# Two decoder layers on 8 cores: in units 3 to 6 of the first attention ScalarE writes the mask into the scores' bank, and the last q head is turned halfway through the output product

## The diff under test

For units 3 to 6 (LAID) the product of identity and mask goes. ScalarE copies the mask, broadcast over the four heads, into the unit's bank two iterations' steps ahead, and the score products add to it. So the turned key can no longer pass through that bank: it takes the first quarter of ps_t, the first three q heads take the other three, ScalarE copies these four in one go, and the last q head is turned into ps_t halfway through the output product and copied by itself, after output_hi in ScalarE's list.

```diff
+    LAID = (3, 4, 5, 6)
...
         def turn_qk(m):
+            if m in LAID:
+                pe.wait_ge(roped, m)
+                pe.wait_ge(qkT_done, m)
+                pe.transpose(ps_t[:, 0:P], qk[:, GQ:GQ + HD], ident[:, :])
+                for h in range(REP - 1):
+                    last = pe.transpose(ps_t[:, (h + 1) * P:(h + 2) * P], qk[:, h * HD:(h + 1) * HD], ident[:, :])
+                last.then_inc(four_turned, 1)
+                return
...
+        def turn_last(m):
+            pe.wait_ge(four_kept, LAID.index(m) + 1)
+            pe.transpose(ps_t[:, 0:P], qk[:, GQ - HD:GQ], ident[:, :]).then_inc(tq_done, 1)
+
         def scores(m):
             pe.wait_ge(qkT_done, m + 1)
             s = ps_s[m % 2]
-
-            pe.matmul(s[:, :], ident_r[:, :], mask_r[:, :, :].rearrange("p h k -> p (h k)"), start=True, stop=False,
-                      skip_group_check=True)
+            if m in LAID:
+                pe.wait_ge(mask_laid, LAID.index(m) + 1)
+            else:
+                pe.matmul(s[:, :], ident_r[:, :], mask_r[:, :, :].rearrange("p h k -> p (h k)"), start=True, stop=False,
+                          skip_group_check=True)
...
             for h in range(REP):
+                if h == REP // 2 and halfway:
+                    halfway()
...
-                project_out(m - 2)
+                project_out(m - 2, halfway=(lambda: turn_last(m + 1)) if m + 1 in LAID else None)
...
+        def copy_four(m):
+            act.wait_ge(four_turned, LAID.index(m) + 1)
+            act.wait_ge(scores_done, m - 1)
+            act.activation(qkT[:, m % 2, 0:GQ], ps_t[:, :], ACT.Copy).then_inc(four_kept, 1)
+
+        def copy_last(m):
+            act.wait_ge(tq_done, m + 1)
+            act.activation(qkT[:, m % 2, GQ:GQ + HD], ps_t[:, 0:P], ACT.Copy).then_inc(qkT_done, 1)
+
+        def lay_mask(m):
+
+            act.wait_ge(exp_done, m - 1)
+            act.activation(ps_s[m % 2][:, :].rearrange("p (h k) -> p h k", h=REP),
+                           mask[:, :].unsqueeze(1).to_broadcast([P, REP, S]), ACT.Copy).then_inc(mask_laid, 1)
...
             exps(m)
-            if m < M - 2:
+            if m + 1 in LAID:
+                copy_four(m + 1)
+            elif m < M - 2:
                 copy_qk(m + 1)
             values_hi(m + 1)
             if 1 <= m < M - 2:
                 output_hi(m - 1)
+            if m + 1 in LAID:
+                copy_last(m + 1)
+            if m + 2 in LAID:
+                lay_mask(m + 2)
```

More of the change, by code:

```diff
@@ L561, in attention0 @@
      xt_done, xt_hi, xt_lo, proj_done, rope_mul, first_roped, roped, v_done, v_hi, v_lo, tq_done, qkT_done,
-     scores_done, max_done, exp_done, recip_done, norm_done, pt_done, pt_hi, pt_lo, pv_done, ot_hi, ot_lo,
+     four_turned, four_kept, mask_laid, scores_done, max_done, exp_done, recip_done, norm_done, pt_done, pt_hi, pt_lo, pv_done, ot_hi, ot_lo,
      wo_done) = core.sems("a0_", (
@@ L565, in attention0 @@
          "xt_done xt_hi xt_lo proj_done rope_mul first_roped roped v_done v_hi v_lo tq_done qkT_done "
-         "scores_done max_done exp_done recip_done norm_done pt_done pt_hi pt_lo pv_done ot_hi ot_lo "
+         "four_turned four_kept mask_laid scores_done max_done exp_done recip_done norm_done pt_done pt_hi pt_lo pv_done ot_hi ot_lo "
          "wo_done"))
@@ L654, in scores @@
             s = ps_s[m % 2]
-            pe.matmul(s[:, :], ident_r[:, :], mask_r[:, :, :].rearrange("p h k -> p (h k)"), start=True, stop=False,
-                      skip_group_check=True)
+            if m in LAID:
[3 more added lines that the diff above has]
+                          skip_group_check=True)
+            first = HD if m in LAID else 0
+            keys = qkT[:, m % 2, 0:HD] if m in LAID else qkT[:, m % 2, GQ:GQ + HD]
             for h in range(REP):
-                last = pe.matmul(s[:, h * S:(h + 1) * S], qkT[:, m % 2, h * HD:(h + 1) * HD],
-                                 qkT[:, m % 2, GQ:GQ + HD], start=False, stop=h == REP - 1, skip_group_check=True)
+                last = pe.matmul(s[:, h * S:(h + 1) * S], qkT[:, m % 2, first + h * HD:first + (h + 1) * HD], keys,
+                                 start=False, stop=h == REP - 1, skip_group_check=True)
             last.then_inc(scores_done, 1)
@@ L677, in weigh_values, with project_out @@
                        True, True).then_inc(pv_done, 1)
-        def project_out(m):
+        def project_out(m, halfway=None):
             g, b = divmod(m, B)
```

## The program it belongs to

```python
def _L0_attn_ref(x, Wq, Wk, Wv, Wo):
    q = (x @ Wq).reshape(B, S, N_HEADS, HEAD_DIM).transpose(0, 2, 1, 3)
    k = (x @ Wk).reshape(B, S, N_KV_HEADS, HEAD_DIM).transpose(0, 2, 1, 3)
    v = (x @ Wv).reshape(B, S, N_KV_HEADS, HEAD_DIM).transpose(0, 2, 1, 3)
...
    q = q * cos + _rotate_half(q) * sin
    k = k * cos + _rotate_half(k) * sin
...
    scores = jnp.einsum('bhqd,bhkd->bhqk', q, k) / scale
    causal = jnp.tril(jnp.ones((S, S), dtype=bool))
    scores = jnp.where(causal[None, None], scores, -jnp.inf)
    attn = jax.nn.softmax(scores, axis=-1)
    out = jnp.einsum('bhqk,bhkd->bhqd', attn, v)
    out = out.transpose(0, 2, 1, 3).reshape(B, S, N_HEADS * HEAD_DIM)
    return out @ Wo
```

## The kernel as it stood

| what | value |
| --- | --- |
| time, median of 2 runs | 222.55 us (221.85 to 223.24) |
| profiled execution: its time / span of its slowest core | 223.2 us / 221.3 us |
| TensorE busy (share of the span) | 206.9 us (93%) |
| VectorE, ScalarE, GpSimd busy | 156.7, 124.7, 137.1 us |
| chain that ended last, TensorE's share | 70% |
| granted TensorE clock of the eight cores | 0.97 to 1.0 |

### Profiler output for the unedited kernel

How to read it: one execution, slowest core, us unless ns; L and a number is a source line. 1 busy time by engine, 2 the same in 40 slices (tenths; PEclk the granted TensorE clock), 3 DMA queues, 4 the chain that set the end, 5 groups by cost and what they waited for, 6 DMA issues and landing times.

```text
span 221.3 us, 4504 instructions; the slowest of 8 cores (215.6 to 221.3 us)
## 1 busy us (share of the span) xinstructions
PE 206.9 (93%) x1519; PEld 191.2 (86%) x1519; DVE 156.7 (71%) x385; ACT 124.7 (56%) x303; POOL 137.1 (62%) x137
## 2 busy tenths in 40 slices
PE   7689969999898999999899999999999999999994
PEld 7577758999787799899899999997587899999994
DVE  2575936888877498568999997675566856556655
ACT  2557738566783614457657767777553069566230
POOL 1458969678488799593987898867025535654200
PEclk9999999999999999999999999999999999888888
DMA  6982699932960395044465546544400031530001
GB/s 154 235 287 55 192 286 275 334 125 46 253 239 0 90 306 235 1 145 145 142 187 194 191 151 217 205 148 144 141 0 3 0 103 43 157 130 0 1 3 47
DMA packets 13670, 31.03 MB, mean 140 GB/s; under 512 B 2256, under 2 KB 6736, under 8 KB 13264
## 3 DMA queue, kind: packets, MB, share of 16 engines
q1 hardware_dynamic: 13504, 29.04, 42.7%
q0 software_dynamic: 144, 1.70, 2.3%
HBM read 30.48 MB, written 0.26 MB: 139 GB/s over the span
## 4 chain that ended last, share of the span: by engine, by line
PE 70%; DVE 11%; DMA 6%; POOL 4%; ACT 3%; issue 3%; SPq 1%; DVEq 0%; POOLq 0%; ACTq 0%
PE bank L108 16%; PE bank L110 15%; PE bank L109 15%; DMA a_wo_raw<-in_L_attn_Wo 3%; DMA a_w_raw<-in_L_attn_W 3%; PE bank L387 3%; PE bank L389 3%; PE bank L388 3%; PE bank L659 2%; PE bank L482 2%; POOL in_l L124 1%; PE bank L649 1%; PE bank L1715 1%; DVE a_rc L925 1%; PE bank L1286 1%
## 5 line engine op out<-in xcount | busy, mean ns | idle before, releaser
L124 POOL TENSOR_TENSOR in_l<-in_raw,in_h 128x512 fp32r<-128x512 f32 x26 | 34.6, 1334 | 28.2 <-ACT in_h L120 16.2
L108 PE MATMUL bank<-f_xT_h,in_h 128*128 128x256 f32 (+1 forms) x164 | 47.5, 289 | 0.0
L109 PE MATMUL bank<-f_xT_l,in_h 128*128 128x256 f32 (+1 forms) x164 | 47.3, 288 | 0.0
L110 PE MATMUL bank<-f_xT_h,in_l 128*128 128x256 f32 (+1 forms) x164 | 47.1, 287 | 0.0
L124 POOL TENSOR_TENSOR out_l<-out_raw,out_h 128x512 fp32r<-128x512 f32 x21 | 27.9, 1331 | 9.6 <-ACT out_h L120 9.6
L110 PEld LDWEIGHTS bank<-f_xT_h,in_l 128*128 128x128 f32 (+1 forms) x164 | 32.4, 198 | 0.0
L109 PEld LDWEIGHTS bank<-f_xT_l,in_h 128*128 128x128 f32 (+1 forms) x164 | 32.3, 197 | 0.0
L108 PEld LDWEIGHTS bank<-f_xT_h,in_h 128*128 128x128 f32 (+1 forms) x164 | 32.3, 197 | 0.0
L120 ACT ACTIVATE in_h<-in_raw 128x1024 fp32r<-128x1024 f32 x21 | 22.2, 1055 | 5.0 <-DMA out_raw<-in_L_out 5.0
L108 PE MATMUL bank<-out_h,f_h_h 128*128 128x256 f32 (+1 forms) x82 | 24.1, 294 | 0.2 <-issue 0.2
L109 PE MATMUL bank<-out_l,f_h_h 128*128 128x256 f32 (+1 forms) x82 | 23.8, 290 | 0.0
(11 more groups left out here) (212 smaller groups left out, 583.5 us busy)
## 6 DMA issues: line engine op xcount, KB each, us to landing
in_raw<-in_L_in SPq DMA_DIRECT2D x21, 512.0 KB, 3.6
out_raw<-in_L_out SPq DMA_DIRECT2D x21, 256.0 KB, 4.0
taps_sb<-in_taps SPq DMA_DIRECT2D x2, 2048.0 KB, 12.8
a_wo_raw<-in_L_attn_Wo SPq DMA_DIRECT2D x4, 512.0 KB, 6.9
picked<-in_pick POOLq DMA_DIRECT2D x1, 1664.0 KB, 13.1
a_w_raw<-in_L_attn_W SPq DMA_DIRECT2D x4, 384.0 KB, 7.6
a_w_raw<-in_L_attn_W SPq DMA_DIRECT2D x2, 768.0 KB, 6.4
x<-in_x SPq DMA_DIRECT2D x1, 256.0 KB, 3.3
```

The lines of the kernel that those rows point to most:

```text
L108: pe.matmul(out, lh, rh, start=start, stop=False, **more)
L109: pe.matmul(out, lh, rl, start=False, stop=False, **more)
L110: return pe.matmul(out, ll, rh, start=False, stop=stop, **more)
L124: return eng.tensor_tensor(dst, src, hi.bitcast(F32), ALU.subtract)
```

## A guess before measuring

TensorE was taken to set the pace where the change acts. Stalls of 4.0 us less 0.9 us saved on mask products gave 3.1 us, added to 222.55 us: about 225.6 us, range 223.9 to 227.1.

## Measured

Run time went up by 1.8%.

The changed kernel takes 226.98 us (median of 11 runs, 226.03 at the lowest) against 222.97 us for the kernel before (median of 10). The ratio is 1.0181, with an interval of 1.0150 to 1.0213: slower by about 4.0 us (3.3 to 4.7). Ratios leave disturbed runs out, the plain medians do not, so the ratio is the number to go by.

The account below looks back on a forecast made before the run.

Parts of the forecast that it names:

- The direction: Whole kernel: slower by 3.1 us, 222.55 us to about 225.6 us.
- the place: ScalarE's list, iterations preparing units 3 to 6: the last head's copy stands behind the eviction into oT_h, and scores need it.
- it reaches the end whole: End of the attention and the experts behind: fed from or bound by TensorE, so the whole loss was expected at the end.
- The size of the stall: TensorE before the next scores, from the output product's end: about 1.0 us per unit, 4.0 us in all.
- The 0.15: ScalarE: 0.15 us from the end of the output product (about 48.6) to the eviction into oT_h.
- The mask product's 0.23 us: TensorE, from 48.53 to the first score product at 48.76: four units without it give back 0.9 us.
- ScalarE has room for the mask writing: ScalarE in these units: it waits 4.7 us anyway, so mask writings of 0.5 us each fit.
- The price of a mask writing: ScalarE: estimated at 0.5 us each, like the spacing of its 128x512 evictions.
- The named other side, 221.6 us: Eviction doesn't really hold the copy, or slack behind the attention absorbs the stalls: only the mask's saving is left, 221.6 us.

## Review

### Why the prediction was right, and which terms were off

**Main cause: TensorE waits for a ScalarE copy that stands behind an eviction in ScalarE's list.** The eviction of a unit's output into oT_h waits for the end of the output product of the unit before, since oT_h, the turned output of a unit, has one buffer there. The change put the copy of the last turned head behind it, and the next scores need that copy. After the change TensorE waits for it four times, 0.9 us each, 3.7 us in all; before, there was no such wait. From start to start each stop costs 1.08 us, the products behind it come 0.10 us slower, and the mask product that left TensorE gives back 0.23: 0.95 us per unit, 3.8 us in all, where the ratio says about 4.0. With the copy put ahead of the eviction, and nothing else touched, all four waits vanish and the kernel takes 220.45 us beside 221.24 us of the kernel before (ratio 0.9990, 0.9965 to 1.0014), instead of 1.8% more. With the copy one place later still, behind the mask writing, the waits grow to 5.2 us and the ratio to 1.0258.

**The direction was right, and so was the place.** I had said that the loss comes from this order, that it strikes once in each of four iterations, and that it reaches the end whole. It does: on the slowest cores the loss is 3.77 us at the last of the four units, 3.76 at the next norm, 3.7 in the span. I forecast 3.1 us more; by the ratio it is 4.0 us (3.3 to 4.7). Of the distance between 225.6 and 226.98 us another 0.4 us is the kernel before, which took 222.97 us and not 222.55.

**The size of the stall was taken too small.** From the end of the output product on I summed 0.15 us to the eviction, 0.49 to the copy, 0.27 for the copy and 0.05 to TensorE, and rounded these 0.96 us to 1.0. Measured in the trace after the change, from the last part's end at 50.56, they are 0.10, 0.49, 0.27 and 0.06, 0.92 us. The 0.15 was misread: in the chain of the kernel before the output product ends at 48.69, not at 48.6, and the eviction started at 48.79. Two things around the pieces were left out. In a running stream the next product starts 0.12 us after the last part starts, and not after its 0.28 us; from start to start the gap is 50.28 to 51.48, 1.20 us, where before it was 48.41 to 48.53, 0.12 us. So a stop costs 1.08 us. And the products after a stop come slower at first: from the first score product to the turning of the probabilities it is 0.99 us (51.48 to 52.47), before 0.89 us (48.76 to 49.65). Per unit that is 1.08 + 0.10 - 0.23 = 0.95 us, four times 3.8 us, where I had 1.0 - 0.23 and 3.1 us. It is luck that the misread piece and the rounding up made part of this good: with 0.92 us the same sum gives 2.8. The profile before shows this slower start too: the mask product that followed a wait took 0.50 us, those in the stream 0.39.

The Trainium skill, in "TensorE: Matmul & The Clock Gate", section "Step-by-step: what each phase is for", says that products in a stream hide each other's drain and an isolated one cannot. This trace agrees: 0.28 us long, 0.12 us apart.

**The mask product's 0.23 us was right, but what it brings is not.** I had counted the four mask products that leave TensorE as 0.9 us saved in full. With the copy put ahead of the eviction, undisturbed units run 6.12 us after each other instead of 6.35, exactly 0.23 less. Yet the kernel with the mask written by ScalarE and that with the mask product on TensorE (both with the copy ahead and the last head turned halfway through the output product) take 220.45 and 220.55 us. The four products save 0.92 us; 0.36 us go in the first of the periods (6.48 instead of 6.12: the values' product waits for the low part of the probabilities, which VectorE makes from a high part that ScalarE evicts only behind the mask writing and a split of weights) and 0.52 us at the handover to unit 7 (5.89 us for 5.37). My step that ScalarE has room for the mask writing, since it waits 4.7 us in these units, failed here: the room is in its waits for the output product, not in front of the exponentials, where it would be needed. In the changed kernel this doesn't show: all its periods are 7.3 us, and its handover to unit 7 is 5.37 us as before.

The price of a mask writing was well estimated: 0.5 us expected, 0.52 us from its start to the next instruction's (51.31 to 51.83). The Trainium skill, in "ScalarE: Activation LUTs", section "What ACT_TABLE_LOAD costs", gives 186 ns and 0.833 ns per element for such an operation, and 93 ns of overlap between two: an estimate of 520 ns for 512 elements, and the trace agrees.

**The named other side, 221.6 us, did not come.** It was the case in which the stall costs nothing and only the mask products' saving is left, because the eviction doesn't hold the copy or because slack behind the attention takes up the stall. The eviction does hold the copy, and no slack takes up the stall. Nor would 221.6 us have come without the stall: with the copy ahead the kernel is level with the one before, not 0.9 us ahead.

That one buffer of oT_h holds the eviction back is read from the kernel's list of waits and from the trace, in which each of these evictions ends its wait on the output product. A kernel with two buffers there was not run.

### What to carry to other kernels

When a copy is handed to an engine between others, look at what the instruction ahead of it in that engine's list waits for: here a wait that had cost nothing for the whole attention, because nothing behind it was needed so soon, became 1.18 us of TensorE's time per unit (1.08 for the stop, 0.10 for the slower start), 0.95 us after the saved mask product. Price a stop of a saturated TensorE from start to start of its products, and add the slower start, not from end to start. And an engine's total waiting time does not say that it has room: ask whether the room lies ahead of the instruction that others wait for.

### What the runs showed that was not expected

- The first product after a stop is longer by 0.1 us (score products of 0.38 at most against 0.27 in the stream; the mask product 0.50 against 0.39), and the delay stays in the stream behind it. It isn't only a stop that does this: right behind the single turning of a head in the running stream, an output product takes 0.37 us and not 0.28.
- With the stall taken away, removing 0.23 us from each of four units on the engine that bounds them gave nothing at the end, since moving it to ScalarE, 0.52 us each, returned 0.88 of the 0.92 us as two waits in other places: one through VectorE's part of the probabilities, one through GpSimd's rotated keys.
